# Value projections in pairs of tiles, and another order of units, in a two-layer perceiver on one Trainium2 core

## The chip, the core and the metric

One core of a Trainium2 chip runs the whole model as one program. Its engines work side by side and wait for each other by semaphores: TensorE (PE; PEld is its weight load) multiplies matrices into PSUM, VectorE (DVE) and ScalarE (ACT) work on PSUM and SBUF, GpSimd (POOL) on SBUF, and SyncE (SP) issues DMAs. The metric is the device time of one execution in microseconds; lower is better.

## The reference

The input is `x`, 16 batches of 64 tokens of width 256, and a context of 16 x 1601 tokens of width 256. Two layers follow, each with a cross part, a self-attention and a feed-forward part. The change touches the first step alone, the cross-attention of layer 0 (16 heads of width 16):

```python
x = x + _L0_xattn_ref(_layernorm(x, axis=-1), ctx_1024, L0_xattn_Wq, ...)
...
q = query @ Wq + bq
kv = context @ Wkv + bkv
kv = kv.reshape(B, LC, H, D, 2)
k = jnp.transpose(kv[..., 0], (0, 2, 1, 3))
v = jnp.transpose(kv[..., 1], (0, 2, 1, 3))
...
scores = jnp.einsum('bhid,bhjd->bhij', q, k) * SCALE
attn = jax.nn.softmax(scores, axis=-1)
out = jnp.einsum('bhij,bhjd->bhid', attn, v)
return out @ Wout + bout
```

## The kernel before

The cross-attention (function `xattn`) takes some 750 of the 1220 us. It goes through the 16 batches, each in two halves `h` of 8 heads. While a batch is attended to, the keys and values of the next one are projected from the context, whose 1601 tokens are 13 tiles of 128 (the last has 65).

The work is cut into units, and one list, made by `xattn_order`, holds them all. Every engine goes through the same list and does its own part of each unit, so the list is the order on each engine. The units of a half are:

- `mx` 0 to 7: TensorE multiplies queries and keys with the queries as rows (L672), VectorE takes the row maxima (L513). After `mx7` three small VectorE operations end in the negated maxima `nm`.
- `mt`: TensorE transposes the maxima (L678), VectorE copies them as extra rows into the queries (L528).
- `st` 0 to 6: the scores again, now with keys as rows and the maximum subtracted by the extra rows: 8 matmuls per tile, two tiles of keys per unit, one in `st6` (L688). ScalarE takes the exponential into `xa_pt` (L466).
- `pv` 0 to 6: TensorE weighs the values with the exponentials (L699). After `pv6` VectorE copies the sums out (L580).
- `K` 0 to 3: a quarter of the next batch's keys for this half of the heads, 6 matmuls of 400 columns (L600). ScalarE copies it twice (L420, L423), GpSimd makes a rest (L354).
- `V` 0 to 12: one tile of the next batch's values, 6 matmuls of 256 columns (L600), copied out by ScalarE (L433).
- `E`: one matmul that spreads the previous batch's sums (L657), VectorE's reciprocal of them (L546), two GpSimd products (L386, L388). The sums' buffer is free for the next copy (L580) when these are done.
- `Q` every second batch: queries of two batches. `W` 0 and 1 every second batch: output projection of two batches (L662) and its sum into `X` (L552). `cv` 0 and 1: the context of the batch after the next is split (L506, L508, L349).
- In the last two batches `P`, `N`, `as`, `lh`, `wh` prepare the self-attention that follows.

`mx` and `st` share two PSUM score banks by turns (`SC`), the units `K V Q E W N P` share two others (`PJ`). A unit waits until what read its bank two units earlier is done: a `st` unit, for the exponential of the `st` before the last one (`wait_bank`). The exponentials have four buffers.

The list comes from `HALF`, two strings that spell a half out slot by slot. In the first half there stands `... mx7 V V V V mt V V st0 st1 V Q st2 st3 pv0 pv1 pv2 st4 E st5 st6 pv3 ...`; in the second `... mx7 V V V V mt W1 V cv0 st0 st1 V st2 st3 pv0 pv1 st4 st5 cv1 pv2 st6 pv3 ...`. Seven value tiles are in the first half and six in the second.

## Time and profile before

| what | value |
|---|---|
| median of 3 runs (lowest, highest) | 1220.27 us (1219.96, 1221.89) |
| the profiled execution's own time, its span | 1221.89 us, 1220.1 us |
| TensorE busy, share of the span | 1132.0 us, 93% |
| VectorE, ScalarE, GpSimd busy | 688.6, 576.4, 417.3 us |
| exponentials (L466) | 224 in 204.1 us |
| row maxima (L513) | 256 in 243.8 us |
| value copies (L433) | 208 in 79.9 us |

Busy time is the union of an engine's instructions; register, branch and semaphore instructions are not in it. Matmuls overlap as they are pipelined, so a matmul's duration is longer than the step from its start to the next one's start, and times on TensorE are best read from start to start. Idle time counts only where the engine is the one that the others wait for.

### The profile page before, as it was taken

How to read it: one execution, taken by the hardware profiler on the slowest of the kernel's cores; microseconds unless marked ns; L12 is line 12 of the kernel's file. 1: busy time of each engine (PE TensorE's matmuls, PEld its weight loads, DVE VectorE, ACT ScalarE, POOL GpSimd, SP SyncE). 2: the span in 40 equal slices, each digit the busy share in tenths (PEclk: the TensorE clock that was granted, in tenths of full speed). 3: DMA queues.
4: the chain of work that ended last, by engine and by line, in shares of the span. 5: the costliest groups of instructions: out<-in, count | busy, mean ns of one | idle time of the engine just before them, and what ended most of it. 6: DMA issues, size and time to landing. Idle time of an engine off the chain costs nothing. (4 is left out here: it accounts for less than half of the span.)

```text
span 1220.1 us, 32628 instructions
## 1 busy us (share of the span) xinstructions
PE 1132.0 (93%) x13923; PEld 1014.3 (83%) x13923; DVE 688.6 (56%) x1131; ACT 576.4 (47%) x965; POOL 417.3 (34%) x377
## 2 busy tenths in 40 slices
PE   4799999999999999999999999977798999989788
PEld 3799999999999999999999988866577777767678
DVE  6555755755756756756656654437664222655742
ACT  4465555555555555555555565436631322212510
POOL 5623423423423423433424425626244122123000
PEclk9899999999999999999999999979989999999889
DMA  6856675585585585595495475059122511336024
GB/s 197 191 137 149 148 152 141 144 165 140 129 181 139 123 188 137 116 195 132 105 203 133 105 170 106 13 198 316 46 78 96 177 62 42 113 124 246 2 82 173
DMA packets 62871, 167.61 MB, mean 137 GB/s; under 512 B 24920, under 2 KB 36648, under 8 KB 59656
## 3 DMA queue, kind: packets, MB, share of 16 engines
q1 hardware_dynamic: 59704, 159.35, 51.8%
q0 software_dynamic: 1872, 5.13, 1.1%
q8 instruction: 111, 1.82, 0.6%
q10 hardware_dynamic: 1152, 1.05, 0.3%
q14 instruction: 32, 0.26, 0.1%
...
## 5 line engine op out<-in xcount | busy, mean ns | idle before, releaser
L513 DVE TENSOR_REDUCE xa_mx<-xa_sc 128x2 f32<-128x804 f32 x256 | 243.8, 990 | 37.9 <-PE xa_sc L672 37.2
L466 ACT ACTIVATE xa_pt<-xa_sc 128x1024 f32<-128x1024 f32 (+1 forms) x224 | 204.1, 961 | 74.5 <-PE xa_sc L688 74.3
L688 PE MATMUL xa_sc<-xa_queries,xa_keys 104*128 104x128 f32 (+1 forms) x1664 | 203.2, 272 | 3.3 <-ACT xa_pt L466 2.7
L688 PEld LDWEIGHTS xa_sc<-xa_queries,xa_keys 104*128 104x128 f32 (+1 forms) x1664 | 190.8, 187 | 11.1 <-ACT xa_pt L466 4.0
L600 PE MATMUL xa_pj<-xa_ctx_hi,xa_wk 128*128 128x400 f32 (+1 forms) x512 | 158.2, 351 | 0.6 <-DVE X L552 0.3
L600 PE MATMUL xa_pj<-xa_wv,xa_ctx_hi 128*128 128x256 f32 (+1 forms) x832 | 157.3, 287 | 0.5 <-ACT xa_wv L420 0.4
L672 PE MATMUL xa_sc<-xa_keys,xa_queries 96*128 96x402 f32 x512 | 136.2, 367 | 11.2 <-DMA xa_keys<-xa_kst_hi 6.6
L349 POOL TENSOR_TENSOR xa_ctx_lo<-xa_raw,xa_ctx_hi 128x1600 fp32r<-128x1600 f32 (+1 forms) x32 | 116.3, 3636 | 67.6 <-DVE xa_ctx_hi L506 65.0
L600 PEld LDWEIGHTS xa_pj<-xa_wv,xa_ctx_hi 128*128 128x128 f32 (+1 forms) x832 | 126.3, 184 | 6.4 <-issue 5.0
L354 POOL TENSOR_TENSOR xa_kst_lo<-xa_wk,xa_kst_hi 128x400 fp32r<-128x400 f32 x64 | 67.4, 1053 | 149.8 <-ACT xa_kst_hi L423 149.8
L600 PE MATMUL xa_pj<-xa_wv,xa_ctx_lo 128*128 128x256 f32 (+1 forms) x416 | 116.4, 280 | 0.0
L699 PE MATMUL xa_op<-xa_pt,xa_values 128*32 128x64 f32 x6656 | 112.3, 221 | 1.4 <-issue 1.0
L433 ACT ACTIVATE xa_values<-xa_pj 128x256 f32<-128x256 f32 (+1 forms) x208 | 79.9, 384 | 70.1 <-PE xa_pj L600 70.1
L672 PEld LDWEIGHTS xa_sc<-xa_keys,xa_queries 96*128 96x128 f32 x512 | 89.8, 191 | 26.3 <-DVE xa_mx L513 13.9
L699 PEld LDWEIGHTS xa_op<-xa_pt,xa_values 128*32 128x32 f32 x6656 | 98.2, 110 | 8.3 <-issue 1.9
L600 PEld LDWEIGHTS xa_pj<-xa_ctx_hi,xa_wk 128*128 128x128 f32 x512 | 97.8, 192 | 1.7 <-DVE xa_qst L540 0.5
L420 ACT ACTIVATE xa_wk<-xa_pj,xa_bk 128x400 f32<-128x400 f32 x64 | 38.0, 594 | 114.3 <-PE xa_pj L600 113.8
L600 PE MATMUL xa_pj<-xa_ctx_lo,xa_wk 128*128 128x400 f32 (+1 forms) x256 | 89.5, 350 | 0.0
L354 POOL TENSOR_TENSOR xa_kst_lo<-xa_wv,xa_kst_hi 128x400 fp32r<-128x400 f32 x64 | 67.4, 1053 | 61.9 <-ACT xa_kst_hi L423 61.9
L546 DVE RECIPROCAL xa_rec<-xa_pj 128x256 f32<-128x256 f32 x16 | 28.1, 1758 | 92.2 <-PE xa_pj L657 92.2
L600 PEld LDWEIGHTS xa_pj<-xa_wv,xa_ctx_lo 128*128 128x128 f32 (+1 forms) x416 | 76.6, 184 | 0.0
L386 POOL TENSOR_TENSOR xa_o<-xa_o,xa_rec 128x256 f32<-128x256 f32 x16 | 11.7, 732 | 185.8 <-DVE xa_rec L546 185.8
...
## 6 DMA issues: line engine op xcount, KB each, us to landing
xa_keys<-xa_kst_hi SPq DMA_DIRECT2D x256, 200.2 KB, 4.8
xa_keys<-xa_kst_lo SPq DMA_DIRECT2D x128, 200.2 KB, 5.0
...
```

Source lines behind the costliest of these rows:

```text
L349: nc.gpsimd.tensor_tensor(ctx_lo[:, :, lo:hi], raw[:, :, lo:hi], ctx_hi[:, :, lo:hi].bitcast(f32), ALU.subtract).then_inc(lo_done, 1)
L354: nc.gpsimd.tensor_tensor(kstage[h][1][:, lo:hi], kraw[u % 2][:, 0:hi - lo], kstage[h][0][:, lo:hi].bitcast(f32), ALU.subtract).then_inc(k ...
L386: nc.gpsimd.tensor_tensor(o_sb[:], o_sb[:], rec[:], ALU.mult).then_inc(on_done, 1)
L420: nc.scalar.activation(kr[:, 0:hi - lo], PJ[bank(step)][:, 0:hi - lo], ACT.Identity, bias=bk[:, h:h + 1]).then_inc(free["K"], 1)
L433: nc.scalar.activation(vdst, PJ[bank(step)][0:rows, 0:D].rearrange("p (h s) -> p h s", s=D0), ACT.Copy).then_inc(free["V"], 1)
L466: nc.scalar.activation(PT[ptslot(step)][0:rows, 0:nt], SC[bank(step)][0:rows, 0:nt], ACT.Exp, scale=float(D0) ** -0.5).then_inc(ex_done, 1)
L513: nc.vector.tensor_reduce(mx[:, u // 2, 2 * (u % 2):2 * (u % 2) + 2], SC[bank(step)][:, :, 0:MXN], AX.X, ALU.max).then_inc(mx_done, 1)
L546: nc.vector.reciprocal(rec[:], PJ[bank(step)][:, 0:4 * S].rearrange("p (a n) -> p a n", a=4)).then_inc(rec_done, 1)
L600: last = mm(out, l, r, start=n_ == 0, stop=n_ == len(todo) - 1)
L672: last = mm(SC[bank(step)][:, kk, 0:MXN], QS[b % 2][0:96, pr, :], KS[0:96, pr, lo:lo + MXN], start=True, stop=True)
L688: last = mm(SC[bank(step)][0:rows, kk, a * P:(a + 1) * P], KS[:, 2 * a + h, kt * P:kt * P + rows], QS[b % 2][:, 2 * a + h, :], start=True, ...
L699: last = mm(OP[h][32 * j:32 * j + 32, a * S:(a + 1) * S], V[b % 2][0:rows, kt * VROW + hd * VW:kt * VROW + hd * VW + 32], PT[ptslot(("st", ...
```

## The change

Two things are changed. First, a `V` unit now projects two value tiles (256 columns each) into the two halves of one 512-column bank, so there are 7 units per batch (six of two tiles, one of the short tile) where there were 13. The semaphore comes after the second tile; ScalarE still copies each tile with an instruction of its own. Second, the list is built by a function, `xattn_phase`, from rules: where the key units stand among the maxima, two `V` units before `mt` and one after, what follows which `st`, and `pv0` to `pv2` after `st3`, `pv3` to `pv6` after `st6`.

```diff
-HALF = ("m0 m1 K m2 m3 K m4 m5 K m6 K m7 V V V V t V V s0 s1 V Q s2 s3 p0 p1 p2 s4 E s5 s6 p3 p4 p5 p6",
...
+WEIGHED_AFTER = {3: (0, 1, 2), 6: (3, 4, 5, 6)}
...
+def xattn_phase(b, h, fill, chain, late, between={}):
+    out, fill, late = [], list(fill), dict(late)
+    for u in range(8):
+        out.append(("mx", b, h, u))
+        if fill and (u in (1, 3, 4, 6) or u >= 1 and len(fill) > 4):
+            out.append(fill.pop(0))
+        out += between.get(u, [])
+    out += fill + chain[:2] + [("mt", b, h, 0)] + chain[2:3]
+    for g in range(7):
+        out.append(("st", b, h, g))
+        if g == 0:
+            out += chain[3:]
+        out += late.get(g, [])
+        out += [("pv", b, h, u) for u in WEIGHED_AFTER.get(g, ())]
+    return out
...
+        queries = {2: [("Q", b // 2 + 1, 0, 0)]} if b % 2 and b + 1 < B else {}
+        e = [("E", b - 1, 0, 0)] if b else []
...
+        o += xattn_phase(b, 0, K(b + 1, 0), V(b + 1, 0, 4), {1: e} | queries, between[0])
+        o += xattn_phase(b, 1, K(b + 1, 1) + w, V(b + 1, 4, 7), {1: split(b + 2)[:1], 4: split(b + 2)[1:]} | split_early, between[1])
...
-                    vdst = V[b % 2][0:rows, u * VROW:(u + 1) * VROW].rearrange("p (h s) -> p h s", s=VW)[:, :, 0:D0]
-                    nc.scalar.activation(vdst, PJ[bank(step)][0:rows, 0:D].rearrange("p (h s) -> p h s", s=D0), ACT.Copy).then_inc(free["V"], 1)
+                    vdst = V[b % 2][0:rows, 2 * u * VROW:(2 * u + nt) * VROW].rearrange("p (k h s) -> p k h s", k=nt, s=VW)[:, :, :, 0:D0]
+                    vsrc = PJ[bank(step)][0:rows, 0:nt * D].rearrange("p (k h s) -> p k h s", k=nt, s=D0)
+                    for kk in range(nt):
+                        ins = nc.scalar.activation(vdst[:, kk], vsrc[:, kk], ACT.Copy)
+                    ins.then_inc(free["V"], 1)
...
+                    for kk in range(2 if u < 6 else 1):
+                        kt = 2 * u + kk
...
+                        last = split_product(dst[0:rows, kk * D:(kk + 1) * D], [(ctx_hi[:, ch, cs], ctx_lo[:, ch, cs]) for ch in range(CH)],
+                                             [(wv[0][:, ch, :], wv[1][:, ch, :]) for ch in range(CH)])
+                    last.then_inc(full["V"], 1)
```

A half with `V` units now reads, in the first half, `... mx7 V0 V1 mt V2 st0 V3 st1 E st2 Q st3 pv0 pv1 pv2 st4 st5 st6 pv3 ...`, and in the second `... mx7 V4 V5 mt V6 st0 st1 cv0 st2 st3 pv0 pv1 pv2 st4 cv1 st5 st6 pv3 ...`. Eight value tiles are in the first half and five in the second. Where a second half has `W`, both `W` units stand before `mt`.

Place one, on TensorE: the score phase of a second half (batch 7), from `st0` to `pv6`. `xa_sc` are the score banks, `xa_pj` the projection banks, `xa_op` the weighted values; 16 score matmuls are two `st` units, 16 value matmuls one `pv`. Before:

```order
L688 MATMUL xa_sc<-xa_queries,xa_keys 128x128 x16
L600 MATMUL xa_pj<-xa_wv,xa_ctx_hi 65x256 x2
L600 MATMUL xa_pj<-xa_wv,xa_ctx_lo 65x256
L600 MATMUL xa_pj<-xa_wv,xa_ctx_hi 65x256 x2
L600 MATMUL xa_pj<-xa_wv,xa_ctx_lo 65x256
L688 MATMUL xa_sc<-xa_queries,xa_keys 128x128 x16
L699 MATMUL xa_op<-xa_pt,xa_values 32x64 x32
L688 MATMUL xa_sc<-xa_queries,xa_keys 128x128 x16
L699 MATMUL xa_op<-xa_pt,xa_values 32x64 x16
L688 MATMUL xa_sc<-xa_queries,xa_keys 65x128 x4
L699 MATMUL xa_op<-xa_pt,xa_values 32x64 x56
```

The same place now, from the tile ahead of `st0` on (what was L688 is L691, L699 is L702):

```order
L600 MATMUL xa_pj<-xa_wv,xa_ctx_hi 65x256 x2
L600 MATMUL xa_pj<-xa_wv,xa_ctx_lo 65x256
L600 MATMUL xa_pj<-xa_wv,xa_ctx_hi 65x256 x2
L600 MATMUL xa_pj<-xa_wv,xa_ctx_lo 65x256
L691 MATMUL xa_sc<-xa_queries,xa_keys 128x128 x32
L702 MATMUL xa_op<-xa_pt,xa_values 32x64 x48
L691 MATMUL xa_sc<-xa_queries,xa_keys 128x128 x16
L691 MATMUL xa_sc<-xa_queries,xa_keys 65x128 x4
L702 MATMUL xa_op<-xa_pt,xa_values 32x64 x56
```

The last value tile went from between `st1` and `st2` to ahead of `st0`, so that `st0` to `st3` follow each other, and `pv2` went from between `st5` and `st6` to `pv1`.

Place two, on TensorE: the score phase of a first half (batch 8). Before:

```order
L688 MATMUL xa_sc<-xa_queries,xa_keys 128x128 x16
L600 MATMUL xa_pj<-xa_wv,xa_ctx_hi 128x256 x2
L600 MATMUL xa_pj<-xa_wv,xa_ctx_lo 128x256
L600 MATMUL xa_pj<-xa_wv,xa_ctx_hi 128x256 x2
L600 MATMUL xa_pj<-xa_wv,xa_ctx_lo 128x256
L688 MATMUL xa_sc<-xa_queries,xa_keys 128x128 x16
L699 MATMUL xa_op<-xa_pt,xa_values 32x64 x48
L688 MATMUL xa_sc<-xa_queries,xa_keys 128x128 x8
L657 MATMUL xa_pj<-xa_o,consts 128x256
L688 MATMUL xa_sc<-xa_queries,xa_keys 128x128 x8
L688 MATMUL xa_sc<-xa_queries,xa_keys 65x128 x4
L699 MATMUL xa_op<-xa_pt,xa_values 32x64 x56
```

The same place now, from the last rows of the value pair that stands between `st0` and `st1` (`E` is L660 now):

```order
L600 MATMUL xa_pj<-xa_wv,xa_ctx_hi 128x256 x2
L600 MATMUL xa_pj<-xa_wv,xa_ctx_lo 128x256
L691 MATMUL xa_sc<-xa_queries,xa_keys 128x128 x8
L660 MATMUL xa_pj<-xa_o,consts 128x256
L691 MATMUL xa_sc<-xa_queries,xa_keys 128x128 x16
L702 MATMUL xa_op<-xa_pt,xa_values 32x64 x48
L691 MATMUL xa_sc<-xa_queries,xa_keys 128x128 x16
L691 MATMUL xa_sc<-xa_queries,xa_keys 65x128 x4
L702 MATMUL xa_op<-xa_pt,xa_values 32x64 x56
```

The value work went from between `st1` and `st2` to between `st0` and `st1`, with one tile more; `E` went from between `st4` and `st5` to between `st1` and `st2`.

## Rows read from the trace of the kernel before

**Rows 1.** Waits on TensorE, 97 to 753 us: who for whom, us, times, longest.
```profile
PE xa_sc L688 <- ACT xa_pt L466: 1.7, 3, 0.9
```

**Rows 2.** Stretch of batches 1 to 14: length, busy us by engine, granted clock, DMA.
```profile
core 0: us, PE busy (x) PEld busy (x) DVE busy (x) ACT busy (x) POOL busy (x), PEclk, DMA share, GB/s
97.80:753.47 655.67, 647.37 (x9763) 611.19 (x9757) 406.63 (x545) 377.64 (x617) 236.54 (x170) 1.00 0.65 146
```

**Rows 3.** Groups by shape: count, busy us, mean ns of one, idle before.
```profile
L466 ACT ACTIVATE xa_pt<-xa_sc 128x1024 f32<-128x1024 f32 x192 | 188.1, 1023 | 74.5 <-PE xa_sc L688 74.3
...
L433 ACT ACTIVATE xa_values<-xa_pj 128x256 f32<-128x256 f32 x192 | 73.9, 385 | 69.8 <-PE xa_pj L600 69.8
```

**Rows 4.** TensorE, second half of batch 7: start, length, count [idle before].
```profile
412.73 1.97 PE L688 MATMUL xa_sc<-xa_queries,xa_keys 104*128 104x128 f32 x16
415.25 1.90 PE L688 MATMUL xa_sc<-xa_queries,xa_keys 104*128 104x128 f32 x16
417.08 1.10 PE L699 MATMUL xa_op<-xa_pt,xa_values 128*32 128x64 f32 x64
...
421.01 1.77 PE L699 MATMUL xa_op<-xa_pt,xa_values 128*32 128x64 f32 x112
```

**Rows 5.** ScalarE, the same half.
```profile
413.85 1.94 ACT L466 ACTIVATE xa_pt<-xa_sc 128x1024 f32<-128x1024 f32 x2 [0.67 <-PE xa_sc L688]
```

**Rows 6.** TensorE and ScalarE, first half of batch 15.
```profile
766.51 1.90 PE L688 MATMUL xa_sc<-xa_queries,xa_keys 104*128 104x128 f32 x16
768.90 2.02 PE L688 MATMUL xa_sc<-xa_queries,xa_keys 104*128 104x128 f32 x16 [0.49 <-ACT xa_pt L466]
770.85 1.55 PE L699 MATMUL xa_op<-xa_pt,xa_values 128*32 128x64 f32 x96
...
767.33 0.60 ACT L459 ACTIVATE xa_wv<-xa_pj 128x512 f32<-128x512 f32 x1 [0.30 <-POOL xa_raw L376]
767.83 1.94 ACT L466 ACTIVATE xa_pt<-xa_sc 128x1024 f32<-128x1024 f32 x2
```

**Rows 7.** TensorE, `pv0` to `pv3` of the first halves of batches 0 and 8.
```profile
69.90 1.55 PE L699 MATMUL xa_op<-xa_pt,xa_values 128*32 128x64 f32 x96
...
73.60 0.45 PE L688 MATMUL xa_sc<-xa_queries,xa_keys 104*65 104x128 f32 x4 [0.22 <-ACT xa_pt L466]
73.98 1.77 PE L699 MATMUL xa_op<-xa_pt,xa_values 128*32 128x64 f32 x112
...
439.77 1.55 PE L699 MATMUL xa_op<-xa_pt,xa_values 128*32 128x64 f32 x96
...
442.19 0.65 PE L657 MATMUL xa_pj<-xa_o,consts 128*128 128x256 f32 x2
442.49 1.44 PE L688 MATMUL xa_sc<-xa_queries,xa_keys 104*128 104x128 f32 x12
443.85 1.87 PE L699 MATMUL xa_op<-xa_pt,xa_values 128*32 128x64 f32 x112
```

**Rows 8.** Start of second halves of batches 0 and 7: TensorE, then VectorE.
```profile
75.69 1.01 PE L672 MATMUL xa_sc<-xa_keys,xa_queries 96*128 96x402 f32 x4
...
83.57 0.40 PE L600 MATMUL xa_pj<-xa_wv,xa_ctx_hi 128*128 128x256 f32 x2
...
400.48 1.01 PE L672 MATMUL xa_sc<-xa_keys,xa_queries 96*128 96x402 f32 x4
...
408.49 0.40 PE L600 MATMUL xa_pj<-xa_wv,xa_ctx_hi 128*128 128x256 f32 x2
...
401.08 0.29 DVE L580 COPY xa_o<-xa_op 128x128 f32<-128x128 f32 x1 [1.60 <-POOL xa_on L388]
```

**Rows 9.** Two stretches (length, TensorE busy, clock, DMA), and key matmuls in each clock.
```profile
48.50:55.30 6.80, 4.94 (x15) 0.50 1.03 209
753.50:776.70 23.20, 22.37 (x332) 1.00 0.45 97
...
52.20 0.54 PE L600 MATMUL xa_pj<-xa_ctx_lo,xa_wk 128*128 128x400 f32 x1
...
401.33 0.34 PE L600 MATMUL xa_pj<-xa_ctx_hi,xa_wk 128*128 128x400 f32 x1
```

More of the change, by code:

```diff
@@ L3 @@
 from contextlib import ExitStack
-import collections
 f32 = mybir.dt.float32
@@ L83, in xattn_order @@
-def xattn_order():
-    K = lambda h, lo, hi: [("K", 0, h, u) for u in range(lo, hi)]
-    V = lambda lo, hi: [("V", 0, 0, u) for u in range(lo, hi)]
-    split = lambda b: [("cv", b, 0, u) for u in range(2)]
-    o = split(0) + K(0, 0, 2) + [("Q", 0, 0, 0)] + K(0, 2, 4) + V(0, 8) + K(1, 0, 4) + V(8, KT) + split(1)
-    for b in range(B):
-        o += xattn_half(b, 0) + xattn_half(b, 1)
+def xattn_phase(b, h, fill, chain, late, between={}):
[13 more added lines that the diff above has]
+    return out
@@ new lines, in xattn_order @@
+def xattn_order():
+    K = lambda b, h: [("K", b, h, u) for u in range(4)] if b < B else []
+    V = lambda b, lo, hi: [("V", b, 0, u) for u in range(lo, hi)] if b < B else []
+    split = lambda b: [("cv", b, 0, u) for u in range(2)] if b < B else []
+    o = split(0) + K(0, 0)[:2] + [("Q", 0, 0, 0)] + K(0, 0)[2:] + V(0, 0, 4) + K(0, 1) + V(0, 4, 7) + split(1)
+    for b in range(B):
+        queries = {2: [("Q", b // 2 + 1, 0, 0)]} if b % 2 and b + 1 < B else {}
+        e = [("E", b - 1, 0, 0)] if b else []
+        if b == B - 1:
+            for h in range(2):
+                unit = lambda m, part: ("P", part, 0, 4 * h + m)
+                project = [unit(0, 0), unit(0, 1), unit(1, 0), unit(1, 1), unit(2, 0)]
+                o += xattn_phase(b, h, project, [unit(2, 1), unit(3, 1), unit(3, 0)], {} if h else {1: e})
+            continue
+        between, split_early = [{}, {}], {}
+        if b == B - 2:
+            between = [{2: [("as", 0, 0, 0)], 5: [("as", 0, 0, 1)]}, {u: [("N", u, 0, 0)] + [("as", 0, 0, u)] * (u in (2, 3)) for u in range(EARLY_TILES)}]
+            split_early = {1 + n: [("lh", 0, 0, n)] for n in range(CH)} | {3 + n: [("wh", 0, 0, n)] for n in range(4)}
+        w = [("W", b // 2 - 1, 0, u) for u in range(2)] if b and b % 2 == 0 else []
+        o += xattn_phase(b, 0, K(b + 1, 0), V(b + 1, 0, 4), {1: e} | queries, between[0])
+        o += xattn_phase(b, 1, K(b + 1, 1) + w, V(b + 1, 4, 7), {1: split(b + 2)[:1], 4: split(b + 2)[1:]} | split_early, between[1])
@@ L96 @@
 EARLY_TILES = 6
-EARLY_STEPS = ({"m2": [("as", 0, 0, 0)], "m5": [("as", 0, 0, 1)]},
-               {f"m{u}": [("N", u, 0, 0)] + [("as", 0, 0, u)] * (u in (2, 3)) for u in range(EARLY_TILES)}
-               | {"s2": [("lh", 0, 0, 0)], "s3": [("lh", 0, 0, 1), ("wh", 0, 0, 0)], "s4": [("wh", 0, 0, 1)], "s5": [("wh", 0, 0, 2)], "s6": [("wh", 0, 0, 3)]})
 EARLY_COLS = [(0, 512), (512, EARLY_TILES * P)]
@@ L424, in _ @@
                 elif k == "V":
-                    rows = P if u < KT - 1 else KLAST
+                    nt = 2 if u < 6 else 1
+                    rows = P if u < 6 else KLAST
                     act.wait_ge(full["V"], nth(*step))
@@ L447, in _ @@
                 elif k == "lh":
-                    act.wait_ge(full["V"], nth("V", B - 1, 0, KT - 1))
+                    act.wait_ge(full["V"], nth("V", B - 1, 0, 6))
                     act.wait_ge(free["N"], EARLY_TILES)
@@ L503, in _ @@
                         if u == 1:
-                            dve.wait_ge(full["V"], nth("V", b - 1, 0, KT - 1))
+                            dve.wait_ge(full["V"], nth("V", b - 1, 0, 6))
                         for ch in range(CH):
@@ L628, in _ @@
                         pe.wait_ge(wv_lo, 1)
-                    rows = P if u < KT - 1 else KLAST
-                    cs = slice(u * P, u * P + rows)
-                    split_product(dst[0:rows, 0:D], [(ctx_hi[:, ch, cs], ctx_lo[:, ch, cs]) for ch in range(CH)],
-                                  [(wv[0][:, ch, :], wv[1][:, ch, :]) for ch in range(CH)]).then_inc(full["V"], 1)
+                    for kk in range(2 if u < 6 else 1):
+                        kt = 2 * u + kk
+                        rows = P if kt < KT - 1 else KLAST
+                        cs = slice(kt * P, kt * P + rows)
+                        last = split_product(dst[0:rows, kk * D:(kk + 1) * D], [(ctx_hi[:, ch, cs], ctx_lo[:, ch, cs]) for ch in range(CH)],
+                                             [(wv[0][:, ch, :], wv[1][:, ch, :]) for ch in range(CH)])
+                    last.then_inc(full["V"], 1)
                 elif k == "Q":
```

29 lines of the change are left out of this document (removed).

## The prediction, made before the changed kernel was run

> **What bounds the kernel now.** I read the totals of the cross-attention stretch first, then the list of waits, then the timelines of TensorE and ScalarE side by side. From batch 1 to the end of batch 14 TensorE is busy 647.37 of 655.67 us and the granted clock is 1.00 [rows 2]. The stretch therefore costs what TensorE has in its queue, and a change of order can only add or remove idle slots of it. Few are left: over those 656 us TensorE's score products waited for ScalarE's exponential three times, 1.7 us in all [rows 1]. That is the work of the present order, because one exponential of a score tile takes 1023 ns on ScalarE [rows 3], while TensorE makes such a tile in 0.915 us (two, `st2` and `st3`, go from 415.25 to 417.08) [rows 4]. With two score banks, the third tile must wait for the first exponential unless something stands between.
>
> **The change part by part.** I count by halves of a batch; `stN`, `pvN`, `mxN` are a half's score, weighted-value and row-maximum units.
>
> *Pairs of value tiles.* The matmuls and the 13 evacuations per batch (385 ns each [rows 3]) stay the same in number and shape; only the semaphore comes once per two tiles. TensorE meets a boundary six times less per batch. I take nothing for it: within the loop, value tiles already follow each other without a wait. Bounds: one evacuation (385 ns) per batch gained, where a tile found its bank still being read, or lost, where the second of a pair is late in front of an exponential: 6 us either way. One tile (0.7 us) moves from the second half to the first; that is zero in the sum.
>
> *(a) Nothing between `st1` and `st2` in the second half.* Before, the last value tile stood there. From `st0` to `pv0` it took 412.73 to 417.08 = 4.35 us [rows 4], of which four score tiles are 3.66 and the value tile 0.69, so no idle slot. Now: the first exponential starts 1.12 us after `st0` (413.85 against 412.73 [rows 4, 5]), ends 1.02 later, and TensorE restarts 0.05 after that, as in batch 15. There, in the first half, `st0` to `st3` already stand without a filler: 0.49 us of idle before `st2`, and 766.51 to 770.85 = 4.34 us to `pv0` [rows 6]. That instance is 0.2 too long, as another evacuation pushed its exponential to 767.83, 1.32 after `st0`. So I take 1.12 + 1.02 + 0.05 = 2.19 to `st2`, then the 1.95 that `st2` and `st3` took there (768.90 to 770.85), 4.14 in all. Against 3.66 that is +0.48. Ends: +0.25 (the evacuation that preceded `st0` is short and the restart is free) and +0.69 (as in batch 15). It applies to the second halves of batches 0 to 13: 14 x 0.48 = 6.7 us. In batch 14's second half ScalarE has extra copies and sets the pace already, and in batch 15's the filler's move saves an idle slot elsewhere: nothing for either.
>
> *(b) `pv2` moves ahead of `st4` in the second half.* It used to stand between `st5` and `st6`. `pv0` to `pv3` took 417.08 to 421.01 = 3.93 us [rows 4]. The new arrangement is already in the trace, in batch 0's first half, which has no `E`: 69.90 to 73.98 = 4.08, with idle before `st6` [rows 7]. +0.15 x 15 = 2.3 us; ends 0 and 0.25.
>
> *(c) `E` leaves the place between `st4` and `st5` in the first half.* In batch 8 the same stretch with `E` in it took 439.77 to 443.85 = 4.08, exactly batch 0's time without it [rows 7]: `E` was free, since the wait for the exponential would have lasted as long. Now this stretch keeps its 4.08, and `E` (0.30 us from its start to `st5`'s) stands between `st1` and `st2`, where the pair of value tiles ahead of `st1` has already covered the first exponential. So `E` is paid: 0.30 x 14 (batches 1 to 14; in batch 15 it falls into the idle slot of [rows 6]) = 4.2 us; ends 0.1 and 0.4.
>
> *(d) `st3` in the first half.* The pair (1.4 us) sits between `st0` and `st1`, so the second exponential starts late: `st1` ends 0.915 + 1.4 + 0.915 = 3.23 after `st0`, its exponential ends 0.21 + 1.02 later, 4.46, plus 0.05. `st2` after `E` ends at 3.23 + 0.30 + 0.915 = 4.45. About 0.1 of idle in the seven even batches 2 to 14; in odd ones `Q` stands there and covers it; batch 0 has neither `E` nor `Q`: 0.3. Sum 1.0 us; ends 0 and 2.
>
> *(e) What is gained.* `E` being earlier, its reciprocal and GpSimd's two products are done before the half ends. Today the copy of the outputs at the start of the second half waits 1.60 us for them on VectorE and pushes the first maximum back; from `mx0` to the first value matmul batch 7 takes 400.48 to 408.49 = 8.01 us, and batch 0, without such a wait, 75.69 to 83.57 = 7.88 [rows 8]. -0.13 in the seven odd batches, 0.9 us; in even ones `W0` hid it. Ends 0 and 2.
>
> *At nothing:* the changed places of keys among the maxima (the first half takes over the second's pattern, VectorE's maxima stay behind), of `cv` (VectorE's stream still has it right after `mt`, hidden behind the score phase) and of `W0`, `W1` (the same matmuls, 0.2 either way per even batch: 1.4 us). SyncE issues the same DMAs in the same order: context load, then keys, a half ahead of their use. What is queued behind the longer waits on TensorE is only the rest of the half, so every idle slot is paid in full.
>
> Sum: 6.7 + 2.3 + 4.2 + 1.0 - 0.9 = 13.3 us. On the profiled execution (1221.89 us, its span 1220.1) that is 1235.2; it was the slowest of three runs, so on their median, 1220.27, I forecast 1233.6.
>
> A rule of the Trainium skill speaks of such idle slots. In "TensorE: Matmul & The Clock Gate", section "A second HAM failure mode: psum-queue depth-cycling", a kernel that stops for a moment between groups as it cycles through banks loses more than the stops, since the clock falls and rises between bursts. By the rule alone the time would be that of the third rival; the trace has disagreed so far, since the half that already has such stops kept 1.00 [rows 9].
>
> **The rivals.** *Not slower.* The idle slots of (a) to (c) don't come, because ScalarE gets ahead: its only other work in a score phase is the value evacuation, and the second half loses one. It decides where an exponential ends before the next-but-one tile is due, that is if start lag plus duration were under 2 x 0.915 us. Then only (e) is left, 0.9 to 2 us, and what the pairs may give, at most 6: 1212 to 1219, say 1218. For it: VectorE's wait in rows 8 is real. Against: 1.12 + 1.02 = 2.14 is over 1.83, and two places in this trace show the idle slots.
>
> *More than one slot per half.* The pair's two evacuations delay the exponential behind them in both halves, as the 0.60 us evacuation in rows 6 did by 0.2: 0.2 to 0.4 in each of 30 halves on top, +6 to +12, 1240 to 1246. Against: the second half's evacuation ahead of `st0` is a single one, and the first half's pair ends within `st0`.
>
> *The clock falls.* At the lower granted level (1.2 GHz, 0.50 in the stretch from 48.5 to 55.3 us, where TensorE was busy for only 4.94 us) a key matmul took 0.54 us instead of 0.34 [rows 9]. One fall as long as that stretch costs 6.8 x (1 - 0.34/0.54) = 2.5 us; one per half over 30 halves would be 75 us, 1295. Against: the first half of batch 15 (753.5 to 776.7), with 0.49 us of idle in it, shows 1.00.
>
> *The change does only half of what it says.* The new order puts `E` where it is covered after all, and (d) is empty: 13.3 - 4.2 - 1.0 = 8.1 us, 1228.4.
>
> **How the numbers follow.** The forecast has 0.66, half of it 0.10, more than one slot 0.12, the falling clock 0.03, not slower 0.09. The ends of (a) to (e) alone, not all on one side, give 13.3 + 5 and - 5; TensorE's stops for its own instructions (up to 0.6 us, at places that shift with the order) add 2. So the range is 1226 to 1241, which takes in the half effect and the near end of the second rival. A difference of 0.2% (2.4 us) is what a measurement of this kernel can tell from none. Slower by more than that has 0.91; within it 0.05 (the not-slower rival at its weak end); faster 0.04.
>
> **What would show it.** The wait of TensorE's score products for the exponential should rise from 3 to some 45 or more times; second halves should show idle of 0.3 to 0.4 us before `st2` and 0.2 before `st6`, first halves before `st6`; VectorE's wait of 1.60 us for GpSimd should be gone; and each pair of batches should be about 1.8 us longer. I am wrong if the score stretches keep their 4.35 and 3.93 us less the moved tile, if TensorE's granted clock falls between 56 and 800 us, or if maxima or key products begin to wait.

## The result, and the profile after

| | before | changed |
|---|---|---|
| median (lowest, highest), 4 runs each on one chip | 1221.08 us (1219.96, 1227.94) | 1254.10 us (1251.84, 1255.89) |
| ratio, 95% interval | | 1.0257 [1.0215, 1.0301] |
| the profiled execution's own time, its span | 1221.89, 1220.1 us | 1256.52, 1254.7 us |
| TensorE's mean granted clock over the span | 0.976 | 0.952 |

The changed kernel is 33.0 us slower on the medians. The forecast was 13.3 us slower, and its range ended at 1241: the direction was right, the time was not. The missing 20 us are TensorE's clock, which falls to 1.2 GHz again and again in the loop. That was the third rival, to which the prediction gave 0.03.

The page of the changed kernel shows it first: TensorE's busy time and its share of the span, and the granted clock in 40 slices of the span.

```profile
PE   1159.7 (92%) x13923; PEld 1039.4 (83%) x13923; DVE 687.3 (55%) x1131; ACT 572.9 (46%) x965; POOL 416.8 (33%) x377
...
PEclk9899998999997999989999989979979999989889
```

TensorE is busy 27.7 us longer than the 1132.0 before, with the same matmuls. If the change had only opened idle slots, busy time would have stayed and idle time grown. The seventh slice and several later ones are below 9, where the stretch before had 1.00 throughout [rows 2].

The next view is that of stretches: start and end, then length, busy time of each engine with the number of instructions, granted clock, and DMA. The rows are batches 1 to 14; the ten batches from the second half of batch 2 to that of batch 12 (used for every kernel below); the second halves of batches 8 and 9; two pieces of the latter; and the first half of batch 15.

```profile
core 0: us, PE busy (x) PEld busy (x) DVE busy (x) ACT busy (x) POOL busy (x), PEclk, DMA share, GB/s
98.27:787.94 689.67, 675.18 (x9764) 635.10 (x9757) 404.55 (x545) 374.98 (x617) 236.96 (x171) 0.96 0.61 139
171.89:660.88 488.99, 480.66 (x6969) 453.99 (x6961) 291.33 (x385) 262.64 (x430) 169.62 (x120) 0.96 0.62 140
466.37:490.06 23.69, 23.22 (x354) 21.87 (x348) 17.42 (x24) 12.53 (x20) 11.42 (x6) 1.00 0.48 102
514.82:541.12 26.30, 25.88 (x339) 24.33 (x332) 17.00 (x21) 12.74 (x20) 11.40 (x6) 0.81 0.58 139
526.91:530.00 3.09, 2.86 (x24) 2.72 (x24) 3.09 (x5) 2.32 (x3) 2.06 (x1) 1.00 0.07 14
530.00:540.20 10.20, 10.20 (x184) 9.79 (x187) 4.26 (x4) 4.57 (x5) 5.15 (x2) 0.50 0.26 79
787.94:810.57 22.63, 22.41 (x334) 19.72 (x328) 11.31 (x14) 10.31 (x16) 15.13 (x16) 1.00 0.46 100
```

The first row answers [rows 2]: 34.0 us longer, of which TensorE is busy 27.8 and idle only 6.2 more. The half of batch 8 kept 1.00. That of batch 9 is the same list of units without `W`, and took 2.6 us more than it: 3.1 us after `st0` the clock went to 0.50 for 10.2 us, while TensorE was busy for all of them.

The timeline of TensorE, and one row of ScalarE, in the second half of batch 7, which kept the clock (start, length, count, idle before), answers [rows 4, 5]:

```profile
432.57 1.97 PE L691 MATMUL xa_sc<-xa_queries,xa_keys 104*128 104x128 f32 x16
434.77 2.02 PE L691 MATMUL xa_sc<-xa_queries,xa_keys 104*128 104x128 f32 x16 [0.23 <-ACT xa_pt L466]
436.71 1.55 PE L702 MATMUL xa_op<-xa_pt,xa_values 128*32 128x64 f32 x96
438.19 2.00 PE L691 MATMUL xa_sc<-xa_queries,xa_keys 104*128 104x128 f32 x16
440.42 0.46 PE L691 MATMUL xa_sc<-xa_queries,xa_keys 104*65 104x128 f32 x4 [0.22 <-ACT xa_pt L466]
440.80 1.77 PE L702 MATMUL xa_op<-xa_pt,xa_values 128*32 128x64 f32 x112
...
433.69 1.94 ACT L466 ACTIVATE xa_pt<-xa_sc 128x1024 f32<-128x1024 f32 x2 [0.73 <-PE xa_sc L691]
```

This is the half as it was forecast. From `st0` to `st2` pass 2.20 us (2.19 in the working), to `pv0` 4.14 (4.14), and `pv0` to `pv3` take 4.09 (4.08). Now the same rows in the second half of batch 9:

```profile
526.91 1.97 PE L691 MATMUL xa_sc<-xa_queries,xa_keys 104*128 104x128 f32 x16
529.11 2.88 PE L691 MATMUL xa_sc<-xa_queries,xa_keys 104*128 104x128 f32 x16 [0.23 <-ACT xa_pt L466]
531.93 2.79 PE L702 MATMUL xa_op<-xa_pt,xa_values 128*32 128x64 f32 x96
534.64 4.12 PE L691 MATMUL xa_sc<-xa_queries,xa_keys 104*128 104x128 f32 x20
538.69 2.50 PE L702 MATMUL xa_op<-xa_pt,xa_values 128*32 128x64 f32 x112
```

Up to `st2` the two halves agree to 0.01 us, the stop of 0.23 included. Then `pv0` to `pv2` take 2.79 instead of 1.55, and from the start of `st4` to that of `pv3` it is 4.05 instead of 2.61. No new wait stands there; even the wait for the exponential ahead of `st6` is gone, since TensorE is now the slower of the two.

The waits of the same stretch, batches 1 to 14 (engine, tile and line, for whom, total, times, longest), answer [rows 1], which had three waits:

```profile
DVE xa_o L580 <- PE xa_op L702: 141.2, 28, 8.8
...
PEld xa_sc L691 <- ACT xa_pt L466: 13.5, 38, 0.4
...
PE xa_sc L691 <- ACT xa_pt L466: 8.0, 36, 0.2
```

Reading starts of units for all halves gives the account of the 36.1 us by which the 16 batches grew (748.6 to 784.7 from the first `mx0` to the end). The undisturbed halves:

| from `mx0` to the next `mx0`, us | before | changed | without the tile (0.70) that moved |
|---|---|---|---|
| first half, odd batch | 23.81 | 24.76 | +0.25 |
| first half, even batch | 22.94 | 23.87 | +0.23 |
| second half, odd batch | 22.23 | 22.02 | +0.49 |
| second half, even batch (with `W`) | 23.28 | 23.69 | +1.11 |

So two batches, an odd and an even one, grow by 2.1 us, and all 16 by 14.4. The other 21.7 us stand in single halves at a lower clock. In the second halves: batches 2 and 6 (27.92 and 28.78 instead of 23.69), 9 and 13 (26.30 and 26.31 instead of 22.02), 3 and 11 (23.59 and 23.58): six halves, 21.0 us. The low stretches there are 3.4, 10.2 or 13.7 us long and cost 1.57, 4.2 to 4.3, and 5.1 us. The rest is in other halves: a fall of 3.4 us in batch 15's second half, one of 3.4 us in batch 2's first half, behind a stop of 1.23 us, and the difference of some shorter disturbances that both kernels have. So eight of the 32 halves have a fall.

### The profile page after: what moved, and what is told of

It is laid out like the page before. It is cut to its first block and busy times, and to the rows that moved or that the text cites. A ratio compares the mean times of both kernels' runs of the same rounds, so it can differ in the third digit from the quotient of the medians.

```text
span 1254.7 us, 32628 instructions
## 1 busy us (share of the span) xinstructions
PE 1159.7 (92%) x13923; PEld 1039.4 (83%) x13923; DVE 687.3 (55%) x1131; ACT 572.9 (46%) x965; POOL 416.8 (33%) x377
## 3 DMA queue, kind: packets, MB, share of 16 engines
q10 hardware_dynamic: 1152, 1.05, 0.2%
## 5 line engine op out<-in xcount | busy, mean ns | idle before, releaser
L691 PE MATMUL xa_sc<-xa_queries,xa_keys 104*128 104x128 f32 (+1 forms) x1664 | 221.9, 285 | 11.9 <-ACT xa_pt L466 9.7
L691 PEld LDWEIGHTS xa_sc<-xa_queries,xa_keys 104*128 104x128 f32 (+1 forms) x1664 | 204.8, 197 | 26.4 <-ACT xa_pt L466 16.2
L702 PE MATMUL xa_op<-xa_pt,xa_values 128*32 128x64 f32 x6656 | 119.6, 234 | 0.3 <-ACT xa_pt L466 0.3
L432 ACT ACTIVATE xa_values<-xa_pj 128x256 f32<-128x256 f32 (+1 forms) x208 | 69.3, 382 | 97.3 <-PE xa_pj L600 97.2
L702 PEld LDWEIGHTS xa_op<-xa_pt,xa_values 128*32 128x32 f32 x6656 | 108.6, 120 | 5.7 <-ACT xa_pt L466 0.5
L580 DVE COPY xa_o<-xa_op 128x128 f32<-128x128 f32 x32 | 9.3, 291 | 182.6 <-PE xa_op L702 182.6
L506 DVE CAST xa_ctx_hi<-xa_raw 128x800 fp32r<-128x800 f32 (+1 forms) x60 | 60.9, 1056 | 12.3 <-PE xa_pj L600 11.8
```

Source lines behind the costliest of these rows:

```text
L432: ins = nc.scalar.activation(vdst[:, kk], vsrc[:, kk], ACT.Copy)
L506: nc.vector.tensor_copy(ctx_hi[:, ch, lo:hi], raw[:, ch, lo:hi]).then_inc(hi_done, 1)
L691: last = mm(SC[bank(step)][0:rows, kk, a * P:(a + 1) * P], KS[:, 2 * a + h, kt * P:kt * P + rows], QS[b % 2][:, 2 * a + h, :], start=True, ...
L702: last = mm(OP[h][32 * j:32 * j + 32, a * S:(a + 1) * S], V[b % 2][0:rows, kt * VROW + hd * VW:kt * VROW + hd * VW + 32], PT[ptslot(("st", ...
```

## The experiments

Units and halves are named as before. Edits that only move units are shown as the list of units. A fall is a stretch at 0.50. Falls are counted in one profile of each kernel, in the second halves of batches 0 to 13, 14 in all ("the 14 halves"); falls elsewhere are told further below. An undisturbed half has neither a fall nor a longer stop than others of its kind. The time is the median, the ratio is to the kernel before on the same chip. Light work means here the score matmuls, of 128 columns, and the weighed values, of 64; dense work means projections such as a value tile's, whose matmuls have 256 columns or more. The reading so far was: with no projection between `st1` and `st2`, `st0` to `st3` follow each other, and there the clock falls.

### Is it the pairs? (s1)

```diff
-... mx7 V4 V5 mt V6 st0 st1 cv0 st2 st3 ...
+... mx7 V8 V9 V10 V11 mt V12 st0 st1 cv0 st2 st3 ...
```

> The changed kernel's list, but each pair of value tiles again as two units with a semaphore each (the pairing undone, the order kept). Three theories on the falls of TensorE's clock in the score phases. Light work: four score units and three weighted-value units follow each other without a projection between. Idle slots: the stops before st2 and st6. Pairing: the bank used in two halves. Light work and idle slots both expect no change: 1250 to 1256 us, 6 to 9 falls between 56 and 800 us. Pairing expects the falls gone, about 1234.

Measured: the runs lie between 1248.8 and 1276.8 us, none of them within the 1250 to 1256 expected, and give no interval; six falls in the 14 halves of the profile, which took 1262.9. The mean clock of these runs goes from 0.967 to 0.938 in the order of their times. Undisturbed halves of odd batches take 24.80 and 22.04, against 24.76 and 22.02 with pairs. So the pairs are not the cause, and in odd batches they are worth nothing, as taken. In even ones a second half without them takes 24.42 instead of 23.69: the second single tile waits 0.63 us for the bank that `W1` still holds.

### Is it the tile's place? (s2, and e5)

s2 also puts the tile back between `st1` and `st2` of second halves. `E` and `pv2` stay where the change put them.

```diff
-... mx7 V4 V5 mt V6 st0 st1 cv0 st2 st3 pv0 pv1 pv2 ...
+... mx7 V7 V8 V9 V10 mt V11 st0 st1 V12 cv0 st2 st3 pv0 pv1 pv2 ...
```

> The same with single units, and one tile back in the second half: seven in the first (one between st0 and st1), six in the second, the last between st1 and st2 as before the change. Light work and idle slots both expect no falls in second halves, and the stop before st2 gone: 1254 - 20 for the falls - 6.7 = about 1227 us. If the falls come from E's new place or from pv2's, they stay: about 1247.

Measured: 1235.52 us (1233.34 to 1236.57), ratio 1.0112 [1.0069, 1.0154]; no fall in a second half. The ten batches:

```profile
168.73:641.24 472.51, 461.94 (x6969) 437.04 (x6961) 290.99 (x385) 264.88 (x430) 169.87 (x120) 1.00 0.64 145
```

The same number of matmuls as in the changed kernel keeps TensorE busy for 461.94 us instead of 480.66, at 1.00. The falls went with the tile's place. The time, though, is 8 us above what was expected. Its excess is in the second halves with `W`, 24.66 us against 23.28 before, so e5 puts `W0` and `W1` back too:

```diff
-... mx6 W0 mx7 W1 V7 V8 V9 V10 mt V11 st0 st1 V12 ...
+... mx2 W0 mx3 K1 ... mx7 V7 V8 V9 V10 mt W1 V11 st0 st1 V12 ...
```

> The kernel s2 (single tiles, the last value tile back between st1 and st2), which took 1235.5 us, and beside it W0 and W1 of even batches at their places of the kernel before. What is left of the change: E between the second and third score unit of first halves and the seventh tile there one unit earlier, and pv2 ahead of st4 in second halves. Theory (the excess of s2 was the bank that W1 holds): second halves of even batches, 24.6 us in s2, take 23.3 to 23.5, no fall in a second half, and the time is 1235.5 less 7 times 1.2: 1226 to 1228 us, the sum of the terms for E, st3 and pv2 (6.6 us) over the kernel before. Rival (it was the neighbour tiles' copies, not W): even second halves stay above 24.2 and the time above 1233.

Measured: 1226.53 us (1224.41 to 1233.99), ratio 1.0047 [1.0025, 1.0069]. Undisturbed halves with `W` take 23.42 to 23.44. What is left of the change here, `E`, the seventh tile of first halves and `pv2`, costs 5.3 us on the medians, 6.6 expected.

### One part alone (e3)

The reverse: the kernel before, with nothing but that tile moved.

```diff
-W1 V c0 s0 s1 V s2 s3 p0 p1 s4 s5 c1 p2 s6
+W1 V V c0 s0 s1 s2 s3 p0 p1 s4 s5 c1 p2 s6
```

> The kernel before, with one thing changed: the last value tile of second halves is issued right behind the one before it, ahead of the first score unit, so that st0 to st3 follow each other there (in batch 15 the last early product likewise). All else, single tiles, E, W and pv2 included, is as before. Theory (this move alone brings the falls of the clock): 14 to 15 second halves each 0.45 to 0.55 us longer by the stop that now stands uncovered, 7 us, and at least three falls to 1.2 GHz in second halves, of 1.5 to 5 us each: 1234 to 1255 us. Rival (the falls need the rest of the change too: E's move, pv2 ahead of st4, the pairs): no fall in a second half, and the stops alone, 1227 to 1230 us.

Measured: 1270.27 us (1265.27 to 1285.02), ratio 1.0432 [1.0364, 1.0501]; eight falls of 10.2 us, and one more in batch 15's second half, whose early product the edit moves too. The time is above the 1234 to 1255 expected, as the falls are more and longer. This is the clearest run of the study: one tile's place makes the kernel before slower than the whole change does. TensorE in the second half of batch 7, and the low stretch in it:

```profile
432.51 1.90 PE L688 MATMUL xa_sc<-xa_queries,xa_keys 104*128 104x128 f32 x16
434.63 2.02 PE L688 MATMUL xa_sc<-xa_queries,xa_keys 104*128 104x128 f32 x16 [0.22 <-ACT xa_pt L466]
436.58 1.79 PE L699 MATMUL xa_op<-xa_pt,xa_values 128*32 128x64 f32 x64
438.31 3.68 PE L688 MATMUL xa_sc<-xa_queries,xa_keys 104*128 104x128 f32 x16
...
436.80:447.00 10.20, 10.20 (x229) 9.46 (x218) 2.64 (x5) 3.56 (x5) 3.61 (x1) 0.50 0.42 138
```

`pv0` and `pv1` end at 0.50, and `st4`, `st5` take 3.68 us instead of 2.00. Halves with a fall take 27.0 to 27.2 (odd) against 22.5, so 4.6 us each. The stop alone costs 0.3 in odd halves and 0.5 in even ones, where 0.45 to 0.55 was expected. The sum, nine falls of 4.6 and 14 stops of 0.4, is 47 us, and the profiled execution is 43 above that of before.

### Is it the stop, or the light work? (s3, s4)

Moving the tile does two things: it opens a stop ahead of `st2`, and it leaves `st0` to `st3` without dense work among them. s3 takes the stop away and leaves the tile where the change put it: it leaves out the exponentials of the second tile of each `st` unit and puts the constant one in their place. s4 takes the first exponential of a second half twice, which makes a stop in the kernel before and leaves the tile between.

```diff
-nc.scalar.activation(PT[ptslot(step)][0:rows, 0:nt], SC[bank(step)][0:rows, 0:nt],
+nc.scalar.activation(PT[ptslot(step)][0:rows, 0:1], SC[bank(step)][0:rows, 0:1],
...
```

> The changed kernel, but each exponential is taken of the first of its two tiles only (the other half of the weights is the constant one, made at the start); TensorE's list is untouched and its stops for the exponential should go. Idle slots: no falls, 1220 to 1224 us. Light work: the falls stay, only the stops' own 10 to 13 us go: 1238 to 1244.

Measured: 1218.15 us (1214.39 to 1222.39), ratio 0.9975 [0.9952, 0.9997]. The stops are gone: 3.70 us from `st0` to `pv0`. Four falls came all the same in the 14 halves, in those of batches 4, 7, 8 and 13. The half of batch 8, then the low stretch in it:

```profile
461.72 4.02 PE L695 MATMUL xa_sc<-xa_queries,xa_keys 104*128 104x128 f32 x32
465.67 2.79 PE L706 MATMUL xa_op<-xa_pt,xa_values 128*32 128x64 f32 x96
468.39 2.29 PE L695 MATMUL xa_sc<-xa_queries,xa_keys 104*128 104x128 f32 x20
...
465.10:468.50 3.40, 3.40 (x101) 3.11 (x100) 3.40 (x4) 0.73 (x2) 2.40 (x2) 0.50 0.02 5
```

TensorE goes through `st0` to `st3` in one piece of 32 matmuls, without a wait, and the clock falls 3.4 us after `st0`. All four falls are short, 3.4 us, and cost 1.5 to 1.8 us each. So a stop is not needed. Yet the time is below what both theories expected, 1220 to 1224 and 1238 to 1244: the four falls cost 6.4 us, where the changed kernel's six cost 21.0, and halves without a fall are 0.9 us shorter than its. In the kernels with stops (changed, s1, d3, d4, e3) falls are more, and 26 of their 36 are longer than 3.4 us. The mean granted clock of s3's ten runs, 0.966 to 0.975, also lies above the 0.952 to 0.956 of the changed kernel's. So the stop has a part in how many falls come and how long they last, unless it is one of the other things that s3 changes, ScalarE's shorter work above all.

```diff
+if u == 0 and h and b < B - 2:
+    nc.scalar.activation(PT[ptslot(step)][0:rows, 0:nt], SC[bank(step)][0:rows, 0:nt],
+                         ACT.Exp, scale=float(D0) ** -0.5).then_inc(e_std, 1)
+    act.wait_ge(e_std, b + 1)
 nc.scalar.activation(PT[ptslot(step)][0:rows, 0:nt], SC[bank(step)][0:rows, 0:nt],
```

> The kernel before, but ScalarE takes the first exponential of the second halves of batches 0 to 13 twice (the first into the same buffer, then again), about 1.0 to 1.2 us more, so that TensorE stops for 0.6 to 0.9 us before st2 with the value tile still ahead of it. Idle slots: falls in several second halves, 1220 + 14 x 0.75 = 1231 and 10 to 20 more, 1241 to 1251 us. Light work: no falls, about 1231.

Measured: 1233.55 us (1228.15 to 1242.13), ratio 1.0105 [1.0038, 1.0171]; no fall in a second half (one in batch 15's first half, told below). The half of batch 9, with the tile's six matmuls between these two rows, then that half as a stretch:

```profile
513.79 1.97 PE L692 MATMUL xa_sc<-xa_queries,xa_keys 104*128 104x128 f32 x16
517.05 2.02 PE L692 MATMUL xa_sc<-xa_queries,xa_keys 104*128 104x128 f32 x16 [0.57 <-ACT xa_pt L470]
...
501.54:524.64 23.10, 22.27 (x344) 20.63 (x339) 16.80 (x21) 14.01 (x22) 11.92 (x7) 1.00 0.50 106
```

The stop of 0.57 us is more than twice that of the changed kernel (0.23), a half grows by 0.85 us, and the clock stays at 1.00 in all 14 halves. A stop of this length is not enough either, as long as the tile stands there.

### Work that computes nothing (d1, d2)

If the missing dense work is the cause, useless work should do as well. d1 puts six matmuls of 256 columns, into a free bank that nobody reads, behind `st1` in the second halves of the changed kernel; d2 puts the same ahead of `st0`.

```diff
+elif k == "D":
+    pe.wait_ge(free["V"], nth("V", b + 1, 0, 5))
+    junk = PJ[bank(("V", b + 1, 0, 5))]
+    for n_ in range(6):
+        mm(junk[:, 0:D], wv[0][:, n_ % CH, 0:P], wv[0][:, n_ % CH, :], start=n_ == 0, stop=n_ == 5)
...
-... mt V6 st0 st1 cv0 st2 st3 pv0 ...
+... mt V6 st0 st1 D cv0 st2 st3 pv0 ...
```

> The changed kernel with added useless work: in the second halves of batches 0 to 13, six matmuls of 256 columns (a value tile's worth, 0.69 us, on constant operands, read by nobody) between st1 and st2. Light work, the theory now that the falls came without stops too and stops with a tile ahead of them brought none: no falls in those halves, the stop before st2 covered, so 0.69 - 0.5 = 0.2 us more in each and some 20 less for the falls: 1236 to 1240 us, less with more work. Rival, that a fall is a matter of the stretch as a whole or of E's and pv2's new places: falls stay, 1254 + 3 = 1257.

Measured: 1244.67 us (1238.71 to 1249.85), ratio 1.0202 [1.0147, 1.0256]; no fall in the 14 halves (one in batch 15's second half, which has no filler). The half of batch 9 (L696 is `st`, L707 `pv`, L630 the useless work), and the ten batches:

```profile
517.40 1.98 PE L696 MATMUL xa_sc<-xa_queries,xa_keys 104*128 104x128 f32 x16
519.21 0.92 PE L630 MATMUL xa_pj<-xa_wv 128*128 128x256 f32 x6
519.97 1.90 PE L696 MATMUL xa_sc<-xa_queries,xa_keys 104*128 104x128 f32 x16
521.80 1.55 PE L707 MATMUL xa_op<-xa_pt,xa_values 128*32 128x64 f32 x96
...
171.05:646.27 475.22, 467.76 (x7029) 442.30 (x7021) 291.93 (x385) 261.56 (x430) 169.69 (x120) 1.00 0.63 144
```

60 matmuls more, and 12.9 us less busy time than the changed kernel over ten batches. The useless work lies mostly in the stop (a half grows by 0.25 us, not by its 0.76). On the medians the gain is 9 us and the intervals overlap, so d1 by its time alone would prove little; its clock does the proving. The median is above the 1236 to 1240 expected, and only the profiled execution, 1238.71 us, lies within; what the others lost is open.

> The same useless work ahead of st0 in the same halves. Light work between st0 and pv2: falls stay, 0.6 us more in each half (0.1 of it covers a wait for the maxima): 1258 to 1270 us, given that s1 with the same order ran from 1249 to 1277. Rival, that more work anywhere near keeps the clock up: 1236 to 1244.

Measured: 1250.24 us (1245.84 to 1255.15), ratio 1.0247 [1.0189, 1.0304]; two falls, of 3.4 us each, in the halves of batches 0 and 13. The expectation that the falls would stay was a miss: the clock holds over the ten batches, with the stop still there. The time lies between the two ranges, 1236 to 1244 and 1258 to 1270.

```profile
174.06:651.84 477.78, 467.90 (x7028) 443.25 (x7020) 291.90 (x385) 261.59 (x430) 169.85 (x120) 1.00 0.63 143
```

Dense work right ahead of the score phase thus helps too, though less safely than in its middle. What counts is more than the mere gap between `st1` and `st2`: what stands ahead of `st0` counts too.

### Undoing the other moves (d3, e4, d4, e2)

d3 puts `pv2` back between `st5` and `st6` in second halves, and leaves the rest of the change.

```diff
-... st2 st3 pv0 pv1 pv2 st4 cv1 st5 st6 ...
+... st2 st3 pv0 pv1 st4 cv1 st5 pv2 st6 ...
```

> The changed kernel with pv2 back between st5 and st6 in second halves, step (b) of the prediction undone: pv0 to st6 0.15 us less per half where the clock is 1.00, 2.3 us in all; st0 to st3 stay without a filler, so the falls stay by light work: 1246 to 1254 us. If pv2's place made the falls, 1230.

Measured: 1271.30 us (1267.85 to 1273.84), ratio 1.0403 [1.0348, 1.0458], outside what was expected, on the wrong side. An undisturbed half is 0.14 to 0.17 shorter, as step (b) says, but there are eight falls in the 14 halves, all of 10.2 us or more, 4.5 to 5.7 us each. The half of batch 9 and its low stretch:

```profile
524.91:551.37 26.46, 26.06 (x339) 24.23 (x332) 17.02 (x21) 12.87 (x20) 11.40 (x6) 0.81 0.58 140
540.40:550.60 10.20, 10.20 (x191) 9.51 (x192) 3.92 (x4) 4.61 (x5) 4.81 (x2) 0.50 0.29 92
```

e4 is d3 with the useless work of d1:

```diff
-... st0 st1 cv0 st2 st3 pv0 pv1 st4 cv1 st5 pv2 st6 ...
+... st0 st1 D cv0 st2 st3 pv0 pv1 st4 cv1 st5 pv2 st6 ...
```

> The kernel d3 (the changed kernel with pv2 back between st5 and st6), which had eight long falls and took 1271 us, with the filler of d1 between the second and third score unit of second halves. Theory (what decides is whether anything dense stands among st0 to st3): the falls of second halves go, though the place of pv2 is the same; undisturbed second halves take 0.15 less than those of d1 (22.25 odd, 23.95 even): 22.1 and 23.8, and the time is 1240 to 1244 us, some 28 less than d3. Rival (the place of pv2, which leaves st4 and st5 to follow st3 with only two weighed units between, makes the falls by itself): three or more falls stay in second halves, and the time is above 1252.

Measured: 1244.98 us (1244.61 to 1246.54), ratio 1.0189 [1.0165, 1.0213]; no fall in the 14 halves. 84 useless matmuls made d3 26 us faster, with intervals far apart. Undisturbed halves take 22.13 and 23.79. So `pv2`'s old place makes no falls where dense work stands among the score units; that it makes them worse elsewhere, as d3's eight against six suggest, is not shown. (A fall in the first half of batch 4, which costs 4.9 us with the stop of 1.93 us ahead of it, and one in batch 15's second half, which has no filler, are in this time.)

d4 puts `E` back between `st4` and `st5` in first halves.

```diff
-... st0 V3 st1 E st2 Q st3 pv0 pv1 pv2 st4 st5 st6 ...
+... st0 V3 st1 st2 Q st3 pv0 pv1 pv2 st4 E st5 st6 ...
```

> The changed kernel with E back between st4 and st5 in first halves, steps (c) to (e) undone: 0.3 us less in first halves of odd batches, about none in even ones (st2 and st3 lose E as filler), 0.13 more in odd second halves; the second halves untouched, so the falls stay: 1250 to 1258 us. If E's place made the falls, 1232.

Measured: 1252.00 us (1246.50 to 1255.26), ratio 1.0233 [1.0177, 1.0288]; falls in eight of the 14 halves, seven of them of odd batches, so `E`'s new place is not their cause. First halves of odd batches are 0.36 us shorter (24.40), those of even ones 0.07 longer (23.94). TensorE in the first half of batch 8 in the changed kernel, then the same units in d4:

```profile
457.42 1.01 PE L691 MATMUL xa_sc<-xa_queries,xa_keys 104*128 104x128 f32 x8
458.26 0.65 PE L660 MATMUL xa_pj<-xa_o,consts 128*128 128x256 f32 x2
458.56 2.09 PE L691 MATMUL xa_sc<-xa_queries,xa_keys 104*128 104x128 f32 x16
460.58 1.55 PE L702 MATMUL xa_op<-xa_pt,xa_values 128*32 128x64 f32 x96
...
451.89 1.90 PE L691 MATMUL xa_sc<-xa_queries,xa_keys 104*128 104x128 f32 x16
454.01 1.11 PE L691 MATMUL xa_sc<-xa_queries,xa_keys 104*128 104x128 f32 x8 [0.22 <-ACT xa_pt L466]
455.05 1.55 PE L702 MATMUL xa_op<-xa_pt,xa_values 128*32 128x64 f32 x96
```

From `st1` to `pv0` it is 3.16 us in both. Without `E` a wait for the exponential takes its place in even batches; in odd ones `Q` covers that wait, and there `E` is really paid.

e2 is d1 with `W0` and `W1` at their places of the kernel before.

```diff
-... mx6 W0 mx7 W1 V4 V5 mt V6 st0 st1 D cv0 ...
+... mx2 W0 mx3 K1 ... mx7 V4 V5 mt W1 V6 st0 st1 D cv0 ...
```

> The filler of d1 (six products of 256 columns between the second and third score unit of second halves) and, beside it, W0 and W1 of even batches at their places of the kernel before (after the third maximum unit, and after mt). It is to tell what the move of W costs, apart from the clock: undisturbed second halves of even batches took 23.69 us in the changed kernel against 22.02 in odd ones, a difference of 1.67, and 23.28 against 22.23, 1.05, before. Theory (the move costs some 0.4 to 0.6 us in each of seven even batches, since W1, put ahead of V4, makes V4's bank late): the difference falls back to 1.05 to 1.2, second halves of even batches take 23.3 to 23.5 instead of the 23.94 of d1, and the time is that of d1 less 3 to 4: 1240 to 1242 us. Rival (W costs what it costs wherever it stands, and the excess comes from the pairs): the difference stays at 1.6 to 1.7 and the time at 1244 to 1246.

Measured: 1239.77 us (1236.13 to 1247.79), ratio 1.0148 [1.0097, 1.0200]. Second halves with `W` take 23.46 instead of d1's 23.96: `W`'s move costs 0.5 us in each even batch. They now stand 1.19 over odd ones, against 1.05 before and 1.67 in the changed kernel. No fall in the 14 halves; batches 14 and 15, whose second halves have no filler, have one each there. The ten batches:

```profile
170.89:644.28 473.39, 465.95 (x7028) 442.18 (x7020) 294.58 (x385) 261.85 (x430) 170.12 (x120) 1.00 0.64 145
```

### All kernels side by side

| kernel | among `st0` to `st3` of second halves | stop there | falls in 14 | median us |
|---|---|---|---|---|
| before | value tile | no | 0 | 1221.1 |
| s4 | value tile | yes | 0 | 1233.6 |
| s2, e5 | value tile | no | 0, 0 | 1235.5, 1226.5 |
| d1, e2, e4 | useless matmuls | no | 0, 0, 0 | 1244.7, 1239.8, 1245.0 |
| d2 | nothing (useless matmuls ahead) | yes | 2 | 1250.2 |
| s3 | nothing | no | 4 | 1218.2 |
| changed, s1 | nothing | yes | 6, 6 | 1254.1, 1267.1 |
| d3, d4, e3 | nothing | yes | 8, 8, 8 | 1271.3, 1252.0, 1270.3 |

In the seven kernels with dense work among the score units the clock fell in none of 98 halves; in the six without it and without a filler ahead, in 40 of 84. The second halves of batches 14 and 15 agree: in d4 and e2 the former falls, in seven kernels the latter, each time without dense work among `st0` to `st3`. No kernel that does all the work beat the kernel before: s3, at 0.9975, leaves out half of the exponentials.

First halves show a limit of this reading. Up to batch 14 they have value tiles among `st0` to `st3` in every kernel, and still twelve falls came in those of batches 2 and 4, all behind a longer stop late in the half, 0.85 to 1.93 us, that only some halves have. Of 19 stops of that length in the fourteen profiles, 12 were followed by a fall and 7, one of them in the kernel before, were not. The longest in e5, in batch 4:

```profile
260.83 0.92 PE L689 MATMUL xa_sc<-xa_queries,xa_keys 104*128 104x128 f32 x6 [1.85 <-issue]
261.68 3.21 PE L700 MATMUL xa_op<-xa_pt,xa_values 128*32 128x64 f32 x112
```

So a tile between `st1` and `st2` kept the clock up over the 0.57 us of s4, but a stop of one to two microseconds among the later light units often went with a fall.

## Why the prediction was wrong, by its own steps

**What failed** is the rival "The clock falls", set aside at 0.03, and with it the premise of the sum that a change of order can only add or remove idle slots of TensorE: over batches 1 to 14 its busy time rose by 27.8 us and its idle time by 6.2. In the 14 halves the clock fell six times, at a cost of 21.0 us. Setting the rival aside had three mistakes in it.

- The evidence against it was one half: the first half of batch 15, which has `st0` to `st3` in a row and a stop of 0.49 us, kept 1.00 [rows 6, 9]. s4 leaves that half as it was, with the same stop, and in its profile the clock fell there, 4.2 us after `st0`:

```profile
777.68 1.90 PE L692 MATMUL xa_sc<-xa_queries,xa_keys 104*128 104x128 f32 x16
780.08 2.14 PE L692 MATMUL xa_sc<-xa_queries,xa_keys 104*128 104x128 f32 x16 [0.49 <-ACT xa_pt L470]
...
781.85:785.25 3.40, 3.40 (x101) 3.11 (x100) 0.00 (x0) 1.42 (x2) 0.84 (x1) 0.50 0.02 5
```

In the changed kernel, where `E` stands in the place of that stop, the half is at 1.00, and so are eight of the 14 second halves with `st0` to `st3` in a row. Over the kernels in the table such a half kept its clock about every other time (44 of 84). One instance could not carry a chance of 0.03.

- The mechanism was put down to the stops alone. The runs put it down first to what stands beside them: in the 14 halves s4 has the longer stops and no fall, s3 has no stops and four. The stops seem to add to the number and the length of falls.
- The working of step (a) looked at the moved tile only as a cover for the exponential. Its other effect, dense work taken out of a run of light units, was worth more than the stop: 21 us against 7.

Its price held up better. It took 0.37 us lost per microsecond at the lower clock (2.5 for 6.8); the falls cost 0.37 to 0.46 (5.1 for 13.7, 4.2 for 10.2, 1.57 for 3.4). What was off is the number: eight falls in the loop, where the rival had one in each of 30 halves or none.

The rule quoted from the Trainium skill, "TensorE: Matmul & The Clock Gate", section "A second HAM failure mode: psum-queue depth-cycling", gave the better answer as to the outcome: the clock oscillates, and the loss exceeds the stops (21 us beside 14 us of slots and of `W`), though the time of the third rival, 1295, is far above the one measured. As to the reason the traces are divided: the rule names the short stops between groups, and s3's falls came after 32 matmuls without one and s4's 14 stops of 0.57 us brought none, but the falls of first halves came behind stops of 0.85 to 1.93 us. The measurement decides.

**What held**, where the clock stayed:

- (a) 4.14 to 4.15 us from `st0` to `pv0`, 4.14 predicted; `st2` 2.20 after `st0`, 2.19 predicted.
- (b) `pv0` to the start of `st6`: 3.70 instead of 3.55, +0.15 as predicted; d3 took it back.
- (c) and (d) together: first halves +0.23 to +0.25 where 0.40 (even) and 0.30 (odd) were predicted. The sum was near, its split was not: in even batches `E` and the wait of (d) hide each other, as d4 showed.
- (e) VectorE's wait for GpSimd [rows 8] is gone, and its copy now waits for TensorE alone; the maxima of odd second halves take 7.71 us instead of 7.82, and 7.84 again in d4.
- Pairs of tiles at nothing: s1 in odd batches. TensorE's waits for the exponential rose from 3 to 36, short of the 45 predicted; two batches grew by 2.1 us, 1.8 predicted.

**A term that was mis-sized** is `W`, taken at nothing with 0.2 either way. Of the 1.11 by which even second halves grew, (a) and (b) are 0.65; the rest, some 0.5, is `W`, and e2 says the same. At its old place `W0` stood among the row maxima, where TensorE waits for VectorE now and then (0.16 us ahead of `mx3` in the changed kernel's second half of batch 7, which has no `W`); behind `mx6` and `mx7` it is paid in full. Over seven batches that is some 3.3 us. (c) and (d) fell short by 1.6, and batch 15 gained 0.3: so the sum of the slots and of `W`, 14.4 us, came near to the 13.3 predicted partly because errors offset each other.

What stays open is why light work brings the clock down at all, why one half falls and the next, with the same list, does not, and what sets the length of a fall (3.4 to 13.7 us). Nothing in the order of units tells them apart. Nor was it tried which property of the score and weighed matmuls, against the projections, makes the difference.
